# The modulation product spread over four column strips of TensorE in a one-core adaLN block

## The edit

Each half of 1024 outputs is now issued as four quarters of 256 columns. Quarter q is written to PSUM partitions 32q to 32q+3, so it lies on the q-th strip of 32 columns of the array, and the four quarters share one PSUM bank, at the same columns. The loop over the inner dimension is now the outer one. Whoever read four rows of 1024 from PSUM now makes four copies of 256 columns, each from another group of partitions. The gate's sign is taken from the copy in SBUF, one step later.

```diff
-        def rows_in_psum(m):
-            return ps[0:BATCH, MOD_BANK[m]:MOD_BANK[m] + 2, :].rearrange("p a n -> p (a n)")
+        def quarter_in_psum(m, q):
+            return ps[32 * q:32 * q + BATCH, MOD_BANK[m], 0:QUARTER]
+
+        def quarter_of(rows, q):
+            return rows[0:BATCH, q * QUARTER:(q + 1) * QUARTER]
...
-                act.activation(VEC[0][0:BATCH, :], rows_in_psum(m), ACT.Copy).then_inc(rows_read, 1)
+                for q in range(4):
+                    ins = act.activation(quarter_of(VEC[0], q), quarter_in_psum(m, q), ACT.Copy)
+                ins.then_inc(rows_read, 1)
...
-                dve.tensor_copy(VEC[1][0:BATCH, :], rows_in_psum(m)).then_inc(rows_read, 1)
+                for q in range(4):
+                    ins = dve.tensor_copy(quarter_of(VEC[1], q), quarter_in_psum(m, q))
+                ins.then_inc(rows_read, 1)
...
-                src, sgn, mag = rows_in_psum(3 * g + 2), SGN[0:BATCH, :], MAG[0:BATCH, :]
-                dve.tensor_scalar(sgn, src, 0.0, 2.0, ALU.is_ge, ALU.mult).then_inc(gate_step, 1)
-                dve.tensor_copy(mag, src).then_inc(gate_step, 1)
+                sgn, mag = SGN[0:BATCH, :], MAG[0:BATCH, :]
+                for q in range(4):
+                    ins = dve.tensor_copy(quarter_of(MAG, q), quarter_in_psum(3 * g + 2, q))
+                ins.then_inc(gate_step, 1)
+                dve.wait_ge(gate_step, GATE_STEPS * g + 1)
+                dve.tensor_scalar(sgn, mag, 0.0, 2.0, ALU.is_ge, ALU.mult).then_inc(gate_step, 1)
...
-                for hb in range(2):
-                    for cc in range(C // 2):
-                        last = pe.matmul(ps[0:BATCH, MOD_BANK[m] + hb, :], SC[:, 4 * half + cc, :],
-                                         WM[j % 3][:, cc, hb * HALF:(hb + 1) * HALF],
+                for cc in range(C // 2):
+                    for q in range(4):
+                        last = pe.matmul(quarter_in_psum(m, q), SC[:, 4 * half + cc, :],
+                                         WM[j % 3][:, cc, q * QUARTER:(q + 1) * QUARTER],
                                          start=(half == 0 and cc == 0), stop=(half == 1 and cc == 3))
```

More of the change, by code:

```diff
@@ L36 @@
 HALF = 512
+QUARTER = 256
 MASK_B = 32
```

## The program it belongs to

```python
x = L0_attn_data                                   # 4 x 512 x 1024, f32
mod = (_silu(L0_c) @ L0_wmod).reshape(4, 6, 1, -1) # (4 x 1024) @ (1024 x 6144), f32
sa, ca, ga, sb, cb, gb = (mod[:, i] for i in range(6))
ga = (2 * (ga >= 0) - 1) * jnp.maximum(jnp.abs(ga), 0.25)   # gb likewise
h = _layernorm(x) * (1 + ca) + sa
x = x + ga * (h @ masked_weight.T)                 # "attention": 1024 x 1024, blocks of 32 masked
h = _layernorm(x) * (1 + cb) + sb
x = x + gb * ((silu(h @ w1.T) * (h @ w2.T)) @ w3.T) # w1, w2, w3: 4-bit codes with scales, hidden 2752
```

## The kernel as it stood

| | |
|---|---|
| time, median of 3 (lowest to highest) | 1792.52 us (1789.88 to 1792.76) |
| span of the profiled execution | 1788.8 us |
| TensorE busy (matmuls, L1166 and all others) | 1726.1 us, 96% |
| VectorE busy | 1060.6 us, 59% |
| ScalarE busy | 827.5 us, 46% |
| L1166 (modulation): records, share of the chain that ended last | 192, 3% |
| L1221 to L1223 (attention product), share of that chain | 9% |
| granted clock of TensorE, 75 to 300 us | 1.00 |

### One profiled run, no edit

The page is one execution under the profiler, slowest core; times in us unless marked ns, Lnnn a source line. Parts: engine busy times, 40 slices in busy tenths (PEclk is TensorE's granted clock), DMA queues, the critical chain, the costliest instruction groups (busy, mean ns, idle before and its releaser), DMA issues.

```text
span 1788.8 us, 21571 instructions
## 1 busy us (share of the span) xinstructions
PE 1726.1 (96%) x7458; PEld 1363.1 (76%) x7458; DVE 1060.6 (59%) x1237; ACT 827.5 (46%) x1075; POOL 11.2 (1%) x11
## 2 busy tenths in 40 slices
PE   5799999989999999999999999999999899999997
PEld 1357758878888888888888888888788688788786
DVE  7566567778877777777777777776333311311312
ACT  4423337767766666666666666664332111111110
POOL 0200000000000000000000000000000000000000
PEclk9899999999999999999999999999999899999999
DMA  9565412322322222222222222222355322322313
GB/s 376 215 224 177 153 48 103 124 76 95 104 94 88 85 85 85 85 90 93 85 85 85 91 85 85 85 86 83 91 154 160 109 86 83 117 51 84 117 47 129
DMA packets 70580, 196.64 MB, mean 110 GB/s; under 512 B 7746, under 2 KB 13250, under 8 KB 69514
## 3 DMA queue, kind: packets, MB, share of 16 engines
q1 hardware_dynamic: 70538, 196.10, 33.1%
HBM read 141.25 MB, written 54.82 MB: 110 GB/s over the span
## 4 chain that ended last, share of the span: by engine, by line
PE 83%; DVE 7%; ACT 4%; issue 3%; DMA 2%; DVEq 0%; SPq 0%; ACTq 0%
PE ps L1327 25%; PE ps L1276 15%; PE ps L1278 15%; PE ps L1277 15%; PE ps L1166 3%; PE ps L1221 3%; PE ps L1223 3%; PE ps L1222 3%; DMA w_raw<-w_d 2%; ACT modulated L614 1%; ACT line L588 1%; PE ps L1183 1%; DVE decoded L805 1%; DVE decoded L793 1%; DVE positive_part L803 1%
## 5 line engine op out<-in xcount | busy, mean ns | idle before, releaser
L588 ACT ACTIVATE line<-codes 128x1024 f32<-128x1024 int32 (+1 forms) x520 | 514.6, 1051 | 123.7 <-DVE decoded L793 87.3
L1276 PE MATMUL ps<-ffn_in_hi,w_hi 128*128 128x512 f32 x1344 | 525.1, 391 | 5.8 <-DVE h_tile L1012 5.2
L1277 PE MATMUL ps<-ffn_in_lo,w_hi 128*128 128x512 f32 x1344 | 524.1, 390 | 0.0
L1278 PE MATMUL ps<-ffn_in_hi,w_lo 128*128 128x512 f32 x1344 | 523.9, 390 | 0.0
L1276 PEld LDWEIGHTS ps<-ffn_in_hi,w_hi 128*128 128x128 f32 x1344 | 253.0, 188 | 58.9 <-DVE h_tile L1012 5.6
L1278 PEld LDWEIGHTS ps<-ffn_in_hi,w_lo 128*128 128x128 f32 x1344 | 253.0, 188 | 52.7
L1277 PEld LDWEIGHTS ps<-ffn_in_lo,w_hi 128*128 128x128 f32 x1344 | 253.0, 188 | 52.4
L1071 DVE TENSOR_TENSOR h_lo<-h_raw,h_hi 128x512 fp32r<-128x512 f32 x88 | 60.9, 692 | 344.3 <-ACT h_hi L748 344.3
L748 ACT ACTIVATE h_hi<-h_raw 128x512 fp32r<-128x512 f32 x88 | 55.6, 632 | 406.1 <-PE ps L1327 360.5
L1327 PE MATMUL ps<-w_hi,h_hi 128*128 (+1 forms) x704 | 222.1, 397 | 10.5 <-DVE w_hi L1080 6.4
L1327 PE MATMUL ps<-w_hi,h_lo 128*128 (+2 forms) x704 | 221.9, 397 | 0.0
(11 more groups left out here) (88 smaller groups left out, 1518.9 us busy)
## 6 DMA issues: line engine op xcount, KB each, us to landing
wmod<-wmod SPq DMA_DIRECT2D x12, 2048.0 KB, 13.6
h_raw<-h_d SPq DMA_DIRECT2D x88, 256.0 KB, 3.1
codes<-w12q SPq DMA_DIRECT2D x43, 512.0 KB, 3.4
h_d<-h_tile SPq DMA_DIRECT2D x84, 256.0 KB, 2.3
w_raw<-w_d SPq DMA_DIRECT2D x22, 512.0 KB, 4.2
w_scale<-w3s SPq DMA_DIRECT2D x43, 256.0 KB, 4.6
codes<-w3q SPq DMA_DIRECT2D x21, 512.0 KB, 3.6
w_d<-decoded SPq DMA_DIRECT2D x21, 512.0 KB, 2.6
```

Of the source, the lines that this page charges most:

```text
L588: act.activation(L[(first_line + j) % LSLOTS][0:rows, :], Q[npar][0:rows, :], ACT.Copy, bias=offset, scale=slope).then_inc(line_ready, 1)
L1276: pe.matmul(acc, RH[ring][:, k, :], HH[:, b, k, :], start=(k == 0), stop=False)
L1277: pe.matmul(acc, RH[ring][:, k, :], HL[:, b, k, :], start=False, stop=False)
L1278: last = pe.matmul(acc, RL[ring][:, k, :], HH[:, b, k, :], start=False, stop=(k == C - 1))
```

## Forecast, written ahead of the run

The prediction took the kernel as bound by TensorE, busy 96% of the span. Its terms, 1792.5 - 24 + 2, gave about 1770 us; it predicted 1769 us, 8 in 10 between 1753 and 1795 us.

## Timing with the edit

The kernel now needs 1.7% less time.

The kernel takes 1761.91 us (1761.0 to 1762.93, 4 runs) against 1792.22 us (1789.88 to 1792.76, 4 runs): 30.3 us less, ratio 0.9834, 95% interval 0.982 to 0.9848. The profiled executions have spans of 1759.7 and 1788.8 us, 29.1 us apart.

What follows compares the result with a forecast made beforehand.

Steps and rivals of the forecast that it cites:

- Which units lie on the path: Modulation in the first 240 us: units 4 with 5, 7, 8 with 9, 10 with 11 on the path, 48.5 us.
- How far strips overlap: Modulation products on TensorE: a quarter's second record overlaps only the next quarter's first, halving a unit, 24.2 us off the path.
- second case: Modulation products on TensorE: all four strips overlap, so three quarters of the path's unit time goes, 36.4 us.
- What the small copies cost: Each gate: four quarter copies of an estimated 0.4 us replace one of 1.14 us, 0.5 us more, 1 us on the path.
- What earlier work would collide with: Modulation: weight loads and loads of wmod now asked for sooner cost 1 us more.
- The sum: Whole kernel: 1792.5 - 24 + 2, about 1770 us, with 1769 us predicted.
- Nothing came back later: Attention tiles between modulations: the loop stays on TensorE; VectorE, busy 14.94 of 20 us, leaves room to move up.

## Afterwards

### Why the prediction was right, and the step in it that was wrong

The main cause of the measured 30.3 us: matmuls on different 32-column strips of the array run at the same time. A pair of modulation units fell from 13.84 to 3.61 us. With two halves of 512 columns on two strips it took 6.99 us and the kernel 1769.95 us; with the second half put back on the first strip, in a bank of its own, and nothing else changed, 13.84 us and 1791.59 us, the time of before. Four quarters on one strip were not measured.

The Trainium skill, page "TensorE: Matmul & The Clock Gate", section "Part 3: Packing small matmuls — row/col tiling", has such tiles running concurrently and states 2.38 times for three column tiles. The direction agrees with this trace; here four strips of plain f32 gave 13.84 / 3.61 = 3.83 times.

Point by point:

- **Which units lie on the path: right.** (A unit is one of the twelve half-products of the modulation.) The forecast took seven of the twelve half-products as being on the chain that ends last, 48.5 us in all, the first four as hidden behind VectorE's preparation of the weights, and unit 6 as hidden behind the gate. After the change the first tile starts at 69.99 us against 69.92, though the first four units had shrunk from 32.4 to 14.4 us together. (Each took 3.60 us, twice what a unit takes behind the first tile; the granted clock is 0.50, 1.2 GHz, where the fourth runs; the trace's record of the clock begins at 38.3 us, behind the first three.) TensorE's busy time fell by 56.4 us and the span by 29.1 us.
- **How far strips overlap: wrong.** The step said that each product's two records share a strip, so that in order the second of one quarter could overlap only the first of the next, which halves a unit: 24.2 us off the path. The trace shows four weight loads at a time, a group every 0.21 us, and a unit at about a quarter of its time before (a pair at 3.61 us): 35.9 us off the path. The forecast had the full overlap (36.4 us) as its second case, and that is the one that came. How the engine lets a strip's second record step aside for the next strips isn't shown by the trace; only that four streams run at once.
- **What the small copies cost: mis-sized, harmless.** 0.5 us for each of the two gates was forecast; the two gates together grew by 0.28 us. Four copies of 256 columns took 1.71 us where one of 1024 took 1.14, but the sign, now taken from SBUF, took 0.69 us instead of 1.21.
- **What earlier work would collide with: too small.** 1 us was set aside for loads asked for sooner and for weight loads. It was 6.4 us with everything counted. 3.4 us: because units 4 and 5 end 3.6 us after they begin, the next two loads of wmod into their buffers, 4 MB, are issued within 2.1 us, and some 1.9 MB are still to come when the first gate is stored to HBM; the store took 5.33 us instead of 1.94. With the store issued ahead of those loads it took 1.75 us and the kernel 3.1 us less. 2.65 us: the wait for that gate, which unit 6 used to fill down to 2.8 us, became 11.3 us without work, and TensorE came out of it at 1.2 GHz, half its clock. With 45 products that nobody reads put into the gap, the turn and the tile behind it took 12.07 us instead of 14.41, and the kernel 3.1 us less. The two remedies weren't tried together.
- **The sum: 1769 us against 1761.9, inside the range.** The gain was forecast too small by 11.7 us in one term (24.2 for 35.9) and what comes back too small by 4.4 us in the others (2 for 6.4); the two misses partly cancel, which is luck and no merit of the sum. (Its terms give 1770.3 us; the forecast went 1 us lower.)
- **Nothing came back later.** The chain reaches the same turn of TensorE at 266.54 us before and at 237.09 us after, 29.4 us apart, and the spans are 29.1 us apart: the gain is kept to the end.

### What to carry to other kernels

The product with four stationary columns, cut along its outputs onto four groups of PSUM partitions, ran in about a quarter of the time (3.61 us for 13.84), for the price of a few copies. Count on the path only: of 56 us that TensorE saved, 29 reached the end. When a piece of work between two dependences gets short, look at what it had been filling and spacing out: here the loads that its end releases bunched up in front of a small store that mattered, and the gap that it left let the clock fall. Each cost about 3 us, and a change of a few lines won it back.

### What the runs showed of the hardware

- Strips share the engine almost without loss: pairs of units at 13.84, 6.99 and 3.61 us on one, two and four strips, with plain f32 operands whose products are two records each.
- Weight loads for different strips ran together, four of 87 ns each within about 0.11 us, while matmuls streamed, though they use all 128 rows.
- After 7.6, 8.6 and 11.3 us without work TensorE came back at half clock (1.2 GHz), and the eight-transpose turn behind the gap took 1.97 us each time; after 2.8 us, and where the gap was filled down to 1.09 us, it took 1.16 us.
- A 16 KB store took 1.75 us with no large load ahead of it. Behind the same 4 MB of loads it took longer the nearer their issue lay to its own: 1.94 and 2.31 us where their issue began 12.4 and 12.1 us before the store (the kernel before, and the one with two halves on one strip), 3.54 us at 8.8 us (two strips), and 5.33 us at 7.4 us (four strips).
